# Down products of a mixture of experts: a wide and a narrow matmul into two column ranges, or three matmuls of 256 columns into one

### Which function is being tuned?

```python
# x: (3327, 256), adj: (3327, 3327), 8 experts, the top 2 of them for each row
x = x + adj @ (layernorm(x) * W_gnn)
n = layernorm(x)
gate = n @ Wg + bg
scores, idx = top_k(gate, 2)
weights = softmax(scores)
h = relu(n @ W1[e] + b1[e])          # 256 -> 1024
y = h @ W2[e] + b2[e]                # 1024 -> 256
x = x + sum(weights * y[idx])
```

### What was edited?

The matmul of 512 columns, which took the high part of the hidden values by both parts of the weights into two column ranges, becomes two of 256 columns. All three products of a chunk now go into the first column range. VectorE then reads one range and adds the bias, in one operation. The accumulators keep their size.

```diff
-                        nc.vector.scalar_tensor_tensor(ysum[:, h, :], acc[h][:, 0, :], 1.0 / (S_H * S_W),
-                                                       b2t[:, s, :], ALU.mult, ALU.add).then_inc(ya_rdy, 1)
-                        dve.wait_ge(ya_rdy, NH * t + h + 1)
-                        nc.vector.scalar_tensor_tensor(ysum[:, h, :], acc[h][:, 1, :], 1.0 / (S_H * S_W),
-                                                       ysum[:, h, :], ALU.mult, ALU.add).then_inc(yb_rdy, 1)
+                        nc.vector.scalar_tensor_tensor(ysum[:, h, :], acc[h][:, 0, :], 1.0 / (S_H * S_W),
+                                                       b2t[:, s, :], ALU.mult, ALU.add).then_inc(yb_rdy, 1)
...
-                        w = w2s[:, bass.ds(e, 1), c, :, :].rearrange("p a v d -> p (a v) d")
+                        w = [w2s[:, bass.ds(e, 1), c, v, :].rearrange("p a d -> p (a d)") for v in range(2)]
...
-                            nc.tensor.matmul(acc[h][:, :, :], hsp[:, s, 0, c, at], w, start=(c == 0), stop=False,
-                                             skip_group_check=True)
-                            last = nc.tensor.matmul(acc[h][:, 1, :], hsp[:, s, 1, c, at], w[:, 0, :], start=False,
-                                                    stop=(c == KH - 1), skip_group_check=True)
+                            for n, (xv, wv) in enumerate(((0, 0), (0, 1), (1, 0))):
+                                last = nc.tensor.matmul(acc[h][:, 0, :], hsp[:, s, xv, c, at], w[wv],
+                                                        start=(c == 0 and n == 0), stop=(c == KH - 1 and n == 2),
+                                                        skip_group_check=True)
```

More of the change, by code:

```diff
@@ L275, in gnn_moe @@
         b2_ld = [sem(f"b2_ld{i}") for i in range(2)]
-        h_done, h32_rdy, h_hi, h_lo, y_done, ya_rdy, yb_rdy, y_rdy, z_st = [
-            sem(s) for s in ("h_done", "h32_rdy", "h_hi", "h_lo", "y_done", "ya_rdy",
-                             "yb_rdy", "y_rdy", "z_st")]
+        h_done, h32_rdy, h_hi, h_lo, y_done, yb_rdy, y_rdy, z_st = [
+            sem(s) for s in ("h_done", "h32_rdy", "h_hi", "h_lo", "y_done", "yb_rdy", "y_rdy", "z_st")]
         sexp_rdy, ssum_rdy, srec_rdy, zi_rdy, wn_rdy, wt_rdy = [
```

### What does the profiler show before the change?

How to read it: one execution, slowest core, us unless ns; L and a number is a source line. 1 busy time by engine, 2 the same in 40 slices (tenths; PEclk the granted TensorE clock), 3 DMA queues, 4 the chain that set the end, 5 groups by cost and what they waited for, 6 DMA issues and landing times. The chain is left out here.

```text
span 701.9 us, 17461 instructions
## 1 busy us (share of the span) xinstructions
PE 633.7 (90%) x4664; PEld 457.8 (65%) x4665; DVE 457.5 (65%) x1254; ACT 307.4 (44%) x563; POOL 276.7 (39%) x299
## 2 busy tenths in 40 slices
PE   1678999999999999999917999999999999999991
PEld 1345766676777677777607777777767777776760
DVE  4964776667667666666553777667677766775771
ACT  3555766767666653333302343233233432333331
POOL 3482556565556532121220234233234332433333
PEclk9899999999999999999957999999999999999996
DMA  8458777878687866465141444444334434443432
GB/s 286 142 183 243 267 257 245 309 221 306 243 299 253 280 224 232 150 223 151 46 160 39 64 78 68 64 60 70 59 62 73 75 58 63 67 76 62 69 45 30
DMA packets 84202, 103.51 MB, mean 147 GB/s; under 512 B 46093, under 2 KB 76363, under 8 KB 80843
## 3 DMA queue, kind: packets, MB, share of 16 engines
q1 hardware_dynamic: 71834, 84.72, 39.6%
q0 software_dynamic: 12064, 17.18, 13.7%
q10 hardware_dynamic: 272, 1.20, 0.6%
HBM read 74.36 MB, written 22.71 MB: 138 GB/s over the span
## 5 line engine op out<-in xcount | busy, mean ns | idle before, releaser
L812 PE MATMUL acc<-hid,adjT 128*128 128x512 f16 x676 | 232.5, 385 | 9.6 <-POOL hid L494 9.6
L814 PE MATMUL acc<-hid,adjT 128*128 128x256 f16 x676 | 186.3, 276 | 0.0
L677 DVE SCALAR_TENSOR_TENSOR adjT<-tp,adjT 128x640 f16<-128x640 f32 (+1 forms) x156 | 114.1, 732 | 82.4 <-ACT adjT L411 81.8
L1104 PE MATMUL tp<-adj_in,w1s 128*128 128x256 f16 (+1 forms) x1488 | 161.4, 265 | 1.8 <-issue 1.6
L1104 PEld LDWEIGHTS tp<-adj_in,w1s 128*128 x1488 | 138.0, 98 | 24.5 <-issue 4.1
L1119 PE MATMUL acc<-w2s,hid 128*128 x456 | 149.9, 379 | 2.2 <-issue 1.2
L986 POOL DMA_INDIRECT out_dram<-adj_in,zi x62 | 98.2, 1584 | 128.5 <-ACT adj_in L952 115.3
L1121 PE MATMUL acc<-w2s,hid 128*128 x456 | 124.4, 273 | 0.0
L411 ACT ACTIVATE adjT<-tp 128x640 f16<-128x640 f32 (+1 forms) x156 | 97.5, 626 | 57.1 <-PE tp L797 56.2
L797 PE MATMUL tp<-ident,adj_in 128*128 128x128 f32 x676 | 102.8, 280 | 20.7 <-DMA adj_in<-in_adj_dram 11.6
L812 PEld LDWEIGHTS acc<-hid,adjT 128*128 128x128 f16 x676 | 68.7, 102 | 74.5 <-issue 14.8
(11 more groups left out here) (124 smaller groups left out, 487.1 us busy)
## 6 DMA issues: line engine op xcount, KB each, us to landing
adj_in<-in_adj_dram SPq DMA_DIRECT2D x24, 1663.5 KB, 9.3
wst<-in_L_ffn_W_dram SPq DMA_DIRECT2D x32, 512.0 KB, 4.8
hid<-in_L_ffn_b_dram SPq DMA_DIRECT2D x31, 128.0 KB, 3.3
out_dram<-xin SPq DMA_DIRECT2D x26, 128.0 KB, 2.8
xin<-in_x_dram SPq DMA_DIRECT2D x25, 128.0 KB, 2.1
x_rows<-w1s POOLq DMA_DIRECT2D x7, 260.0 KB, 4.6
adj_in<-in_adj_dram SPq DMA_DIRECT2D x1, 1455.6 KB, 7.8
x_rows<-x_rows ACTq DMA_DIRECT2D x4, 260.0 KB, 5.0
```

Of the source, the lines that this page charges most:

```text
L677: nc.vector.scalar_tensor_tensor(adjT[:, g % NBUF, 1, 0:nb * P], tp[g % 2][:, 0:nb * P], S_ADJ, adjT[:, g % NBUF, 0, 0:nb * P], ALU.mult, ...
L812: nc.tensor.matmul(acc[s][:, :, :], adjT[:, g % NBUF, 0, b * P:(b + 1) * P], hid[:, blk, :, :], start=(blk == 0), stop=False, skip_group_c ...
L814: last = nc.tensor.matmul(acc[s][:, 1, :], adjT[:, g % NBUF, 1, b * P:(b + 1) * P], hid[:, blk, 0, :], start=False, stop=(blk == NT - 1), ...
L1104: last = nc.tensor.matmul(h_ps[c // 2][:, c % 2, slots], w, xT[:, s, xv, k, slots], start=(k == 0 and n == 0), stop=(k == KD - 1 and n == 2))
```

### What were the times without the change?

| | before |
|---|---|
| median of 3 runs | 701.06 us (701.04 to 703.09) |
| the profiled execution's own time | 703.7 us |
| its span | 701.9 us |
| mean granted TensorE clock | 0.965 |
| TensorE matmuls busy | 633.7 us (90%), 4664 matmuls |
| TensorE weight loads busy | 457.8 us (65%), 4665 loads |
| VectorE busy | 457.5 us (65%) |
| ScalarE busy | 307.4 us (44%) |
| GpSimd busy | 276.7 us (39%) |

### Faster or slower?

New time over old: 1.030, so slower.

| | before | after |
|---|---|---|
| median | 701.05 us (6 runs, 700.20 to 703.09) | 722.71 us (6 runs, 720.90 to 724.31) |
| ratio | 1 | 1.030 (95% interval 1.028 to 1.032) |
| the profiled execution's own time | 703.7 us | 724.31 us |
| its span | 701.9 us | 722.5 us |
| mean granted TensorE clock | 0.965 | 0.969 |

The change made the kernel slower by 21.7 us: 722.7 us, where 701.7 us was forecast. The loss lies in the stage of the up and down products: it is 21.4 us longer.

What follows compares the result with a forecast made beforehand. The prediction took TensorE to bound the kernel where the change acts, with VectorE having time to spare. It summed 701.06 + 1.1 (weight loads) - 0.5 (shorter result) = 701.7 us, range 700.0 to 704.2 us.

Steps and rivals of the forecast that it cites:

- the extra weight load is hidden: Down products: one more weight load for each of 456 chunks and halves hides; a tile loses about 0.04 us, +1.1 us.
- the down and up products follow each other with hardly a gap: TensorE's chain of waits between down and up products: hardly any gap, so a chunk's TensorE cost counts; no time added.
- the strongest way to slower: Down products: a tenth of each added 98 ns load shows, +4.5 us, 705.6 us; slower by over 0.3%: chance 0.14.
- the shorter result: VectorE's half-tile result, one 0.43 us operation less: nothing in mid-stage, scatter earlier in the last tiles, -0.5 us.

### Why was the prediction wrong?

The main cause of the 21.7 us: when TensorE's sequencer comes to the branches and register loads behind the down products of a full tile (both halves in use), about 18 matmuls are queued ahead of it, and the change made these 18 last 1.94 us instead of 2.90 us. This control takes 2.1 to 2.6 us. It no longer fits, and TensorE stands idle at nearly every change of tile. From the last down product to the next up product the distances sum to 20.1 us instead of 4.9 us, 15.2 us of the 21.4 us by which the stage grew, and 11.5 us of the 15.2 us lie behind full tiles. That the position of the narrow matmuls decides, and not their number, was shown by two kernels with equally many: narrow matmuls in the first four chunks cost 2.1 us, in the last four 16.5 us.

Point by point:

- Forecast: the extra weight load is hidden, a tile loses 0.04 us, +1.1 us in all. Right. 48 down products take 5.24 us where 16 pairs took 5.20 us. The runs of down products grew by 2.6 us in sum, 1.7 us of which are one tile at half the clock; 0.9 us are left.
- Forecast: the down and up products follow each other with hardly a gap, so the sum is one of matmul times. This is the step that failed: the sum had no term for the time between the products. It took the gapless sequence as given, when it hung on how long the queued work lasted. The sequencer has its own work at each tile, and its reserve was small: in the middle of the stage 2.90 us were queued against about 2.2 us in one tile and 2.6 us in the next. One more register load of about 0.76 us per tile in the kernel before, with its matmuls as they were, made it 12.7 us slower. One load less in every second tile of the changed kernel took its loss from 21.7 to 15.3 us.
- Forecast: the strongest way to slower is that part of the added weight loads shows, 705.6 us. Wrong mechanism, and too small. Between two down products of a full tile the starts stayed 0.109 us apart in the middle of the stage, with a load before each.
- Forecast: the shorter result brings nothing in the middle and 0.5 us at the end. Right. In the tile before the last, the result began at 683.83 us and the scatter at 686.19 us before; after, at 705.01 and 706.92 us, 0.45 us less. From that result's start to the end of the span it was 18.1 us before and 17.5 us after. With the narrow matmuls alone, and both result operations kept, the kernel was as slow, 1.032 (1.030 to 1.035) times the time before.

A second part, 3.7 us of the 15.2 us, lies behind four tiles of one half. There the change doubled the sequencer's register operations for the down products from 8 to 16. In one such tile these took 2.21 us instead of 1.21 us, 0.55 us were queued instead of 1.89 us when the control began, and a gap of 1.3 us followed where there had been none. With only the first four chunks narrow, nearly all that was left of the loss (2.1 us) was of this kind.

A third part is one event of about 4.4 us in the traced execution. The first branch to the down products of a one-half tile took 3.28 us instead of 0.43 us, so 2.7 us passed ahead of those products. Behind this idle time the granted clock was 0.50, and the 24 products took 1.7 us longer than at full clock. An instruction packet of 16384 bytes starts 0.47 us behind the start of that branch; in the kernel before, one had started 2.5 us ahead of it. The Trainium skill, page "Runtime: NRT & Kernel Launch", section "Instruction fetch mechanics", says that instructions come in blocks of 16 KiB and that a taken branch to a block not at hand waits for its fetch; the packet's size agrees. All four kernels with every chunk split have such a branch, of 3.3 to 4.2 us, and in each of them it ended 1.4 us behind the end of an instruction packet that had started after it; the four others have none over 1.1 us. That the branch waits for the packet is read from these times, and that it depends on where the code comes to lie was argued; neither was tried by itself.

The rest is small: 0.1 us between up and down products, 0.9 us among the down products and 0.7 us among the up products.

### What carries over to other kernels?

Where TensorE's program has branches or register loads between stretches of matmuls, compare the time of this control with the time of the matmuls queued ahead of it. A gapless trace says that the control fits, not by how much. Splitting wide matmuls left the columns as they were here and still cost at the next branch. If it must be done, keep the widest matmuls for the end of the stretch, or save register loads. One load less in every second tile won back 6.4 us; one load moved to the other transition won back 5.0 us, as the gaps mostly moved with it. In short stretches count the register operations too.

### What did the runs show of the hardware?

Behind the down products of a full tile the sequencer's lead was constant. With 512 and 256 columns in turn, with 256 alone, and with the split only in the first four chunks, 17 matmuls were left to start when the sequencer reached the branch behind the last one, worth 2.90, 1.94 and 2.80 us. With its weight load for each matmul that is some 36 instructions. Elsewhere the lead was smaller: behind the up products of full tiles mostly 9 to 15 matmuls in the kernel before and 9 in the kernel after, and none behind the up products of a tile of one half. The Trainium skill, page "Advanced Engine Details and Errata", section "Engine Queue Depths", gives a queue depth of 64 for TensorE, with the remark that tiling complicates it; here the measured number decides. By an estimate from that page's figure, 32 matmuls of 0.109 us, 3.5 us, would have been queued behind a full tile, and there would have been no gap.

A register load took the sequencer 0.30 us, and with its register operations and check about 0.75 us. Behind 2.57 us of idle time the granted clock was 0.50 for most of the next 24 matmuls; behind 3.16 us, in the kernel whose register load was moved behind the up products, it stayed at 1.00. So an idle time of this length did not settle by itself whether the clock fell.

And a matmul that starts the sum of one column range also drops what another range of the same accumulator had gathered so far. Where the two ranges of the first chunk were started by two matmuls, one behind the other, the output was off by 0.0566 of its size. Leaving the first chunk's product out of the reference's sum for the first range gives the same 0.0566.
